# Carries joined by two elementwise operations, and ScalarE's node work placed behind the weighted tiles

### What is the reference?

```python
# layer 0: eight heads
alpha = leaky_relu(s[src] + s[dst], 0.2)
m = segment_max(alpha, dst, N)
e = exp(alpha - m[dst])
denom = segment_sum(e, dst, N)
attn = segment_sum(Vh[src] * (e / denom[dst])[:, :, None], dst, N)
# layer 1: messages h[src] * filter(edge_attr_32, edge_weight), summed by dst
# layer 2: one head
a = leaky_relu(sum((h[src] + edge_attr_128 @ We.T + be) * attn, -1), 0.01)
m = segment_max(a, dst, N)
a = exp(a - m[dst])
out = relu(segment_sum(h[src] * (a / (segment_sum(a, dst, N)[dst] + 1e-16))[:, None], dst, N))
# layer 3: relu(segment_sum(xw[src] * norm[:, None], dst, N) + b)
```

### What does the change do?

The restart line of a group of 128 tiles holds three rows of 128 flags instead of one of 129: does slot p differ from slot p-1, from the tile's first slot, from its last slot. With the last two, the carries are brought in by two elementwise `scalar_tensor_tensor` (flag + carry, then the maximum with `maxes`) instead of two scans. The flags come from nine matmuls instead of 21, and their row in memory is 384 elements long instead of 129. In ACT's `batch`, `exponent(j + 1)` with the weighted tiles (and the eight-head loop's `one_hotT`) stands ahead of `act_part`, `act_norm` and `act_own`; the eight-head loop has no node work there, and so keeps its order.

```diff
-FLAGS = P + 1
+FLAGS = 3 * P
...
-                    for bank in range(3):
-                        groups = min(3, GROUPS - 3 * bank)
-                        last = v.tensor_scalar(restart[:, 3 * bank:3 * bank + groups, :], banks[:, bank, 0:groups * FLAGS].rearrange("p (g e) -> p g e", g=groups),
-                                               0.0, -BIG, ALU.not_equal, ALU.mult)
-                    last.then_inc(restart_ready, 1)
+                    for g, bank in enumerate(change_banks):
+                        v.tensor_scalar(restart[:, g, :], banks[:, bank, 0:FLAGS], 0.0, -BIG, ALU.not_equal, ALU.mult)
+                    v.tensor_scalar(restart[:, GROUPS - 1, :].rearrange("p (s e) -> p s e", s=3), banks[:, 0:3, FLAGS:FLAGS + P],
+                                    0.0, -BIG, ALU.not_equal, ALU.mult).then_inc(restart_ready, 1)
...
-                    for g in range(GROUPS):
-                        to = banks[:, g // 3, (g % 3) * FLAGS:(g % 3 + 1) * FLAGS]
-                        for s_, shift in enumerate((1, 0, 2)):
-                            last = nc.tensor.matmul(to, key[:, shift + g * P:shift + (g + 1) * P], change[:, s_, :], start=(s_ == 0), stop=(s_ == 2))
+                    for g, bank in enumerate(change_banks):
+                        nc.tensor.matmul(banks[:, bank, 0:FLAGS], key[:, 1 + g * P:1 + (g + 1) * P], prep_("change"), start=True, stop=True)
+                    for s_ in range(3):
+                        last = nc.tensor.matmul(banks[:, s_, FLAGS:FLAGS + P], key[:, 1 + (GROUPS - 1) * P:1 + GROUPS * P],
+                                                prep_("change")[:, s_ * P:(s_ + 1) * P], start=True, stop=True)
...
+                            if inside(j + 1):
+                                exponent(j + 1, (r + 1) % RING)
+                            if many and inside(j + 3):
+                                one_hotT(j + 3, (r + 3) % 2)
                             if even and k is not None:
                                 node.act_part(act, k, load_ranked(ACT_ENGINE, k))
                             if even and last is not None:
                                 node.act_norm(act, last, load_ranked(ACT_ENGINE, last))
                             if not even and last is not None:
                                 node.act_own(act, last, load_ranked(ACT_ENGINE, last))
-                            if inside(j + 1):
-                                exponent(j + 1, (r + 1) % RING)
-                            if many and inside(j + 3):
-                                one_hotT(j + 3, (r + 3) % 2)
                             if even and last is not None:
                                 node.act_keep(act, last)
...
-                        def scan_on(n, w):
+                        def join_first(n, w):
 
                             dve.wait_ge(carry_ready, n + 1)
-                            v.tensor_tensor_scan(maxes[:, :], restart[:, w, 0:P], maxes[:, :], carry[:, 0:1], ALU.add, ALU.max).then_inc(scan_fwd, 1)
-
-                        def scan_back(n, w):
+                            v.scalar_tensor_tensor(maxes[:, :], restart[:, w, P:2 * P], carry[:, 0:1], maxes[:, :], ALU.add, ALU.max).then_inc(scan_fwd, 1)
+
+                        def join_last(n, w):
 
                             dve.wait_ge(scan_fwd, 2 * n + 2)
-                            v.tensor_tensor_scan(backwards, restart[:, w, 1:FLAGS][:, ::-1], backwards, carry[:, 1:2], ALU.add, ALU.max).then_inc(scan_ready, 1)
+                            v.scalar_tensor_tensor(maxes[:, :], restart[:, w, 2 * P:3 * P], carry[:, 1:2], maxes[:, :], ALU.add, ALU.max).then_inc(scan_ready, 1)
```

More of the change, by code:

```diff
@@ L76 @@
                          ("of_tile1", G), ("tops1", NEIGHBOURS - 2), ("lead", P))
-PREP, PREP_W = columns(("iota_k", STEPS), ("tile", GROUPS), ("p_first", 1), ("p_last", 1), ("change", 3 * FLAGS),
+PREP, PREP_W = columns(("iota_k", STEPS), ("tile", GROUPS), ("p_first", 1), ("p_last", 1), ("change", FLAGS),
                        ("far", NEIGHBOURS))
@@ L277, in build @@
                 at = {}
+                change_banks = (0, 1, 2, 3, 6, 7)
                 @blk.vector
@@ L476, in _ @@
                     pe.wait_ge(idx_dve, at["key"])
-                    change = prep_("change").rearrange("p (s e) -> p s e", s=3)
-                    for g in range(GROUPS):
-                        to = banks[:, g // 3, (g % 3) * FLAGS:(g % 3 + 1) * FLAGS]
-                        for s_, shift in enumerate((1, 0, 2)):
-                            last = nc.tensor.matmul(to, key[:, shift + g * P:shift + (g + 1) * P], change[:, s_, :], start=(s_ == 0), stop=(s_ == 2))
+                    for g, bank in enumerate(change_banks):
[3 more added lines that the diff above has]
+                                                prep_("change")[:, s_ * P:(s_ + 1) * P], start=True, stop=True)
                     last.then_inc(changes, 1)
                     pe.wait_ge(idx_dve, at["where"])
+                    pe.wait_ge(restart_ready, 1)
                     for g in range(3):
                         nc.tensor.transpose(banks[:, 3, g * P:(g + 1) * P], where[:, g * P:(g + 1) * P], ident)
-                    pe.wait_ge(restart_ready, 1)
                     for g in range(3, GROUPS):
@@ L1177, in scan_tiles_back @@
                             dve.wait_ge(scan_fwd, 2 * n + 1)
-                            v.tensor_tensor_scan(backwards, restart[:, w, 1:FLAGS][:, ::-1], backwards, -BIG, ALU.add, ALU.max).then_inc(scan_on_ready, 1)
+                            v.tensor_tensor_scan(backwards, restart[:, w, 1:P + 1][:, ::-1], backwards, -BIG, ALU.add, ALU.max).then_inc(scan_on_ready, 1)
                         def tile_tops(n):
@@ L1266, in all_maxima @@
                             carries(n)
-                            scan_on(n, w)
-                            scan_back(n, w)
+                            join_first(n, w)
+                            join_last(n, w)
                             keep_top(n)
@@ L2391, in constants @@
     part("p_last")[P - 1] = 1
[L2392 to L2398, removed]
+    change = np.zeros((P, 3, P), np.float32)
+    for s, other in enumerate((np.maximum(p - 1, 0), 0 * p, 0 * p + P - 1)):
+        change[p, s, p] += 1
+        change[other, s, p] -= 1
+    part("change")[:] = change.reshape(P, FLAGS)
     part("minus_p")[:, 0] = -p
```

### What did one profiled run look like?

The page is one execution under the profiler, slowest core; times in us unless marked ns, Lnnn a source line. Parts: engine busy times, 40 slices in busy tenths (PEclk is TensorE's granted clock), DMA queues, the critical chain, the costliest instruction groups (busy, mean ns, idle before and its releaser), DMA issues. The chain is left out here.

```text
span 6539.8 us, 87357 instructions
## 1 busy us (share of the span) xinstructions
PE 4100.5 (63%) x13832; PEld 2762.2 (42%) x13833; DVE 3436.5 (53%) x9548; ACT 2139.1 (33%) x6374; POOL 3197.3 (49%) x3432
## 2 busy tenths in 40 slices
PE   7677777676788555555555456666666645555555
PEld 4344444444464444444444344444444422323323
DVE  6466666666653355555555345555555533444444
ACT  1344444444454422222222245454544410000000
POOL 0355555555400255555555445555555546666665
PEclk9755555656698767777777666666666666666666
DMA  2233333333210233333333222222222223333332
GB/s 85 74 93 92 92 90 93 92 92 90 78 48 0 80 93 86 88 88 88 87 89 88 60 69 80 75 76 77 75 78 75 77 67 92 94 94 94 94 93 86
DMA packets 345762, 533.35 MB, mean 82 GB/s; under 512 B 84200, under 2 KB 237899, under 8 KB 345675
## 3 DMA queue, kind: packets, MB, share of 16 engines
q0 software_dynamic: 146432, 386.15, 21.7%
q1 hardware_dynamic: 192187, 139.83, 7.5%
q10 hardware_dynamic: 7056, 6.48, 0.3%
HBM read 502.55 MB, written 29.61 MB: 81 GB/s over the span
## 5 line engine op out<-in xcount | busy, mean ns | idle before, releaser
L719 POOL DMA_INDIRECT e_rows<-table,e_stage x3328 | 3158.0, 949 | 2993.6 <-issue 1343.8
L794 PE MATMUL banks<-e_rows,e_hot 128*128 128x273 f32 (+2 forms) x4992 | 1983.6, 530 | 1104.8 <-issue 556.8
L806 DVE TENSOR_TENSOR acc<-acc,banks 128x273 f32 (+3 forms) x3328 | 1301.6, 391 | 1511.9 <-issue 569.2
L794 PEld LDWEIGHTS banks<-e_rows,e_hot 128*128 128x128 f32 x4992 | 1152.3, 275 | 1522.0 <-issue 743.3
L794 PE MATMUL banks<-e_rows,e_weighted_hot 128*128 128x257 f32 x1664 | 734.1, 578 | 89.8 <-ACT e_weighted_hot L957 48.8
L921 ACT ACTIVATE e_apart<-const,dst_loc 128x128 bf16<-128x128 f32 x1664 | 507.9, 388 | 1.5 <-issue 1.3
L794 PEld LDWEIGHTS banks<-e_rows,e_weighted_hot 128*128 128x128 f32 x1664 | 403.9, 275 | 206.3 <-issue 91.0
L730 ACT COPY e_stage<-src_idx 128x8 int32 (+1 forms) x416 | 80.4, 196 | 1204.5 <-DMA e_rows<-table,e_stage 1159.3
L1043 PE MATMUL banks<-const,e_val 128*64 128x128 f32 (+1 forms) x208 | 73.7, 354 | 557.2 <-DVE e_val L1160 339.5
L1043 PEld LDWEIGHTS banks<-const,e_val 128*64 128x64 f32 (+1 forms) x208 | 22.3, 107 | 666.5 <-issue 665.4
L1622 DVE TENSOR_TENSOR e_rows<-e_rows,banks 128x384 f32<-128x384 f32 (+1 forms) x416 | 154.1, 412 | 261.1 <-DMA table<-n_row 234.0
(11 more groups left out here) (296 smaller groups left out, 5225.4 us busy)
## 6 DMA issues: line engine op xcount, KB each, us to landing
e_edge_in<-in_edge_attr SPq DMA_DIRECT2D x832, 80.0 KB
e_rows<-table,e_stage POOLq DMA_INDIRECT x3328
e_node_rows<-node_line SPq DMA_DIRECT2D x104, 256.0 KB
table<-n_row SPq DMA_DIRECT2D x49, 132.0 KB, 1.7
table<-fn_row ACTq DMA_DIRECT2D x49, 129.0 KB
X<-in_x SPq DMA_DIRECT2D x1, 6272.0 KB, 24.1
values<-table SPq DMA_DIRECT2D x49, 128.0 KB, 2.0
table<-gn_row SPq DMA_DIRECT2D x49, 128.0 KB
```

What stands on the lines that cost most here:

```text
L719: nc.gpsimd.indirect_dma_start(out=rows[:, u, q, 0:width], out_offset=None, in_=table, in_offset=bass.IndirectOffsetOnAxis(ap=stage[:, u, ...
L794: nc.tensor.matmul(banks[:, 2 + q % turn, 0:width], onehot, rows, start=True, stop=True).then_inc(summed_tile, 1)
L806: nc.vector.tensor_tensor(at, at, banks[:, 2 + q % turn, 0:width], ALU.add).then_inc(added, 1)
```

### How fast was the old version?

| | |
|---|---|
| time, median of 3 runs | 6550.39 us (6549.92 to 6564.28) |
| profiled execution, its time / its span | 6541.67 us / 6539.8 us |
| mean granted TensorE clock | 0.679 of full speed |
| busy, whole span | PE 4100.5 us (63%), PEld 2762.2 (42%), DVE 3436.5 (53%), ACT 2139.1 (33%), POOL 3197.3 (49%) |
| 100 to 1840 us, most of it the eight-head loop | PE 1253.4, DVE 1116.2, ACT 795.1, POOL 818.1; granted clock 0.63 |
| 3850 to 5200 us, the one-head loop | PE 890.4, DVE 749.8, ACT 658.7, POOL 694.3; granted clock 0.65 |

### What was expected?

It took both softmax loops as bound by cycles through PE, DVE and ACT, not one full engine; 6550 less 25 (joins) and 62 (earlier exponent) gave 6463, up to 10 us either way for preparation; predicted 6465 us, range 6385 to 6535.

### What happened to the run time?

The kernel now needs 0.58% more time.

| | before | after |
|---|---|---|
| time, median of 10 runs each | 6555.25 us (6548.39 to 6568.36) | 6594.44 us (6578.26 to 6611.23) |
| ratio | | 1.0058, 95% interval 1.0046 to 1.0071 |
| span of the profiled execution | 6539.8 us | 6580.4 us |
| mean granted TensorE clock | 0.679 | 0.682 |
| busy | PE 4100.5, DVE 3436.5, ACT 2139.1 us | PE 4093.0, DVE 3391.3, ACT 2149.4 us |

A forecast was written before the change was run, and what follows sets the result against it.

The forecast's parts named there:

- the node's ReLUs come later by the 2.8 us of the weighted tiles, and have that slack: One-head loop, ACT: the node's ReLUs move behind the weighted tiles, 2.8 us later, at no counted cost.
- this way to the other side: One-head loop: later ReLUs hold PE at the node's transposes, 1 us in 48 pairs, about 6600 us; slower had chance 0.05.
- The gain from the earlier exponent: One-head loop, odd batches: exponent 3.1 us sooner, ahead of the gn_row copy; 1.3 us per pair, 48 pairs, 62 us.
- PE's first product: One-head loop, odd batch: PE's first weighted tile gains 0.5 us, since PE must first finish the batch before.
- The gain from the joins: One-head loop: joins lie between carries and the power the exponent needs; 25 of 41 us of saved DVE work counted.
- the estimated 0.28: DVE, joining carries: a 128-element scalar_tensor_tensor costs about 0.28 us, estimated from 0.36 us over 192, against 0.475 per scan.
- 83: DVE work saved by the joins in both loops: 0.2 us less twice per batch, 0.4 x 208 = 83 us.
- nothing would come of it in the eight-head loop: Eight-head loop: almost none of the joins' 41 us counted, as DVE idles before at_dst for something the scans do not end.
- 3.78 us in every batch: Eight-head loop: DVE stands idle 3.78 us before at_dst in every batch.

The follow-up runs named there:

- the last four: Transposes behind the delta, ReLU late, against the kernel before: 1.0024; then, beside another before: whole change 1.0036, delta first with ReLU late 1.0030, with ReLU early 0.9985.

### Why was the prediction wrong?

- **Main cause.** The node's second ReLU (act_norm, 0.60 us) stands behind the eight weighted tiles in the even batches, and PE, which keeps its order, waits for it in front of the node's transposes, so that what stands behind them comes late. Moving that one ReLU ahead of the exponent again, with all else of the change kept, took the ratio from 1.0058 to 1.0005 (0.9996 to 1.0015); the late ReLUs of the even batches alone, without new carries, gave 1.0063 (1.0045 to 1.0081). The first of the two ReLUs (act_part) stayed late in the kernel that took the loss back.
- **The step that failed first: "the node's ReLUs come later by the 2.8 us of the weighted tiles, and have that slack".** The second one had not. In the kernel before, the transposes start 5.0 us behind the end of the ReLU in one batch (4612.96 to 4617.93) but 1.9 us in another (4531.21 to 4533.12), and under 2.8 us in 23 of 49 blocks. In the trace after, the ReLU ends at 4551.89 and the first transpose starts at 4552.04, with PE idle for 0.89 us before it. PE's waits in front of the transposes that this ReLU ends went from 2 times to 20, and back to 2 with the ReLU moved ahead. The prediction had named this way to the other side, PE held at the transposes by 1 us in each of 48 pairs and about 6600 us, and gave it a chance of 0.05. The cause and the time (6594 us) are those; that the number fits so well is partly luck, since PE's own waits there grew by 17 us (11.9 to 28.8) and not by 48.
- **How 17 us of waits become 38 us.** This is known only in part. In the pair of batches looked at, DVE's scaling waits 0.97 us for the late scale, and the odd batch behind takes 16.53 us, against 15.83 in the kernel before and 15.75 with the ReLU moved ahead; 0.7 us in 48 pairs is 34 us, as much as the one-head loop got longer (1517.6 to 1551.8 us). DVE's waits on the power that end from no engine the profile names went from 4.9 us in 4 times to 46.2 us in 16 times, and with the ReLU moved ahead they are 3.8 us. They are no measure of the loss: with the old scans and the whole new ACT order they are 39.1 us at a loss of 0.33%, and with the ReLU moved ahead, where they are nearly gone, DVE waits 50 us more in front of its adds (204.6 to 254.8 us). With the transposes put behind the delta and the ReLU left late, the kernel was still 0.0045 above the same order with the ReLU early, so a part of the harm does not go over the delta and the scale. Over which step it goes is not shown.
- **The gain from the earlier exponent, 1.3 us in each of 48 pairs, 62 us.** With the copy of gn_row behind the exponent in the odd batches alone the kernel took 6541.38 us against 6552.53, ratio 0.9991 (0.9978 to 1.0004): at most 14 us, and perhaps none. In the batch looked at, the exponent did come about 5 us sooner, but the start of the batch was not set by it: the scale was ready at 4555.85 and DVE took it at 4559.54, behind its own sums, node steps and scans. The prediction followed the exponent to PE's first product and stopped there; the next step, what DVE does when the scale arrives, shows the slack. In the same way ACT's waits for gn_row turned into waits for the power (37.8 us before, 383.7 us after).
- **The gain from the joins, 25 us in the one-head loop.** The mechanism of shorter instructions was right, its size was not: a join takes 0.342 us, not the estimated 0.28, so 55 us of DVE work went and not 83. With the joins alone the kernel took 6543.89 us against 6543.24, ratio 1.0005 (0.9996 to 1.0015): over the whole kernel the interval leaves a gain of at most 3 us. The single trace of that kernel has a one-head loop 16 us shorter and an eight-head loop 13 us longer than before, so where the saved work went is not settled. That nothing would come of it in the eight-head loop was right: DVE's wait for the scores of the destinations rose from 413.2 to 424.1 us there with the joins alone, and to 433.5 with the whole change. But this wait is not 3.78 us in every batch, as the prediction had read from one: waits of this kind (ended by no engine the profile names) are there in 89 of 104, with 4.5 us on average.
- **What stays open.** The ACT order alone gave 1.0033 (1.0022 to 1.0044) and the joins alone nothing, but the two together 1.0058, and the even half of the order alone, with the old scans, 1.0063. Whether the shorter joins make the order's loss larger, or the early exponent of the odd batches gives some of it back, was not tried.

### What carries over to other kernels?

Work that is moved behind something on one engine is late for every engine that keeps its order behind it: before moving it, follow its result to the first consumer and on to what stands behind that consumer, in several batches and not in one, and take the smallest slack (here 1.9 us in one batch and 5.0 in another, for work of 2.8 us). A result that comes sooner is worth only what the next wait leaves of it; if the engine that starts the next batch is busy with its own list, it is worth nothing. Where a reordering holds two moves, run each by itself: here one was harmless and one held the whole loss. A group of waits that grows by about the lost time is no proof: the same wait may only stand in front of another instruction, so compare the length of the batches too.

### What did the runs show of the hardware?

A matmul's record and the moment when its result is taken can lie far apart. The transposed maxima have their matmul at 4558.58 for 0.20 us, and DVE, idle and in front of nothing else, takes them at 4562.81. In the eight-head loop such a wait stands in most batches, in the kernel before too: 398.6 us in 89 of 104 batches before at_dst, 4.5 us each. The Trainium skill ("Perfetto Trace Analysis", section "Summary: the profiler window per engine type") says that for TensorE the profiler gives an estimated end and hides the time of the semaphore. That the matmul's record does not show when DVE is released agrees, and the distance, 4.03 us from the recorded end (4558.78) to DVE's start, is what this trace adds. In front of the power such waits stand 4 times before, 16 times after and 3 times with the ReLU ahead; elsewhere DVE meets a wait in front of an add. Their cause is open.

A join of 128 elements as a scalar_tensor_tensor took 0.342 us, a scan of the same shape 0.475 us.

The product's four matmuls took 1.91 us where the granted clock was 0.50 (1.2 GHz), and 1.13 us where it was 0.90 on average, between that level and 1.00 (2.4 GHz).

The same kernel before took 6543 to 6555 us on the chip or chips of most runs, and 6432 to 6436 us on the two chips of the last four, 1.8% less, with intervals of the ratios about twice as wide; only ratios taken beside each other were compared.
